# Activations of a quantised gated FFN turned by DMA instead of by TensorE

**Profiler page.** The page is one execution under the profiler, slowest core; times in us unless marked ns, Lnnn a source line. Parts: engine busy times, 40 slices in busy tenths (PEclk is TensorE's granted clock), DMA queues, the critical chain, the costliest instruction groups (busy, mean ns, idle before and its releaser), DMA issues.

```text
span 800.7 us, 18034 instructions
## 1 busy us (share of the span) xinstructions
PE 770.3 (96%) x6401; PEld 634.1 (79%) x6401; DVE 607.5 (76%) x852; ACT 444.0 (55%) x1025; POOL 261.7 (33%) x318
## 2 busy tenths in 40 slices
PE   5898989999999999999999999999999999999998
PEld 4687878888888877897788877897788877888753
DVE  5987987899878954898468964898468964886467
ACT  5687767687766544654446634655446634554323
POOL 3876966354512321221212321221212321111011
PEclk9999999999999999999999999999999999999999
DMA  6585766876666545654555545654565545555342
GB/s 196 172 272 176 225 219 220 296 240 221 211 214 203 184 151 187 222 190 167 189 201 190 182 159 190 216 188 157 187 221 183 183 164 186 170 188 182 124 132 79
DMA packets 37963, 152.90 MB, mean 191 GB/s; under 512 B 3608, under 2 KB 4128, under 8 KB 37920
## 3 DMA queue, kind: packets, MB, share of 16 engines
q1 hardware_dynamic: 37376, 152.06, 55.9%
q10 hardware_dynamic: 544, 0.27, 0.1%
HBM read 130.16 MB, written 22.15 MB: 190 GB/s over the span
## 4 chain that ended last, share of the span: by engine, by line
PE 72%; DVE 6%; issue 1%; DMA 1%; POOL 1%; ACT 1%; DVEq 0%; ACTq 0%; SPq 0%; POOLq 0%
PE Y L1143 11%; PE A L1092 11%; PE A L1095 11%; PE A L1094 11%; PE B L1092 8%; PE B L1095 8%; PE B L1094 8%; DVE h L873 2%; DVE h L839 1%; DMA wslots<-w_scratch 1%; PE X L1040 1%; DVE h L833 1%; PE X L1132 1%; DVE q L887 0%; DVE mpart L852 0%
## 5 line engine op out<-in xcount | busy, mean ns | idle before, releaser
L1092 PE MATMUL A<-xT,wslots 128*128 (+1 forms) x1024 | 280.3, 274 | 8.0 <-ACT snapC L617 5.0
L1094 PE MATMUL A<-xT,wslots 128*128 (+1 forms) x1024 | 280.3, 274 | 0.0
L1095 PE MATMUL A<-xT,wslots 128*128 (+1 forms) x1024 | 280.3, 274 | 0.0
L510 POOL TENSOR_TENSOR snapC<-snapC 128x256 f32<-128x256 f32 x128 | 104.0, 812 | 490.3 <-ACT snapC L617 490.1
L1092 PE MATMUL B<-xT,wslots 128*128 (+1 forms) x768 | 210.4, 274 | 2.3 <-DVE h L833 2.2
L1095 PE MATMUL B<-xT,wslots 128*128 (+1 forms) x768 | 210.2, 274 | 0.0
L1094 PE MATMUL B<-xT,wslots 128*128 (+1 forms) x768 | 210.2, 274 | 0.0
L839 DVE SCALAR_TENSOR_TENSOR h<-h,c_all,g 128x512 f32<-128x512 f32 (+1 forms) x128 | 101.6, 793 | 104.4 <-ACT g L640 103.9
L1092 PEld LDWEIGHTS A<-xT,wslots 128*128 128x128 f16 x1024 | 100.5, 98 | 24.5 <-ACT snapC L617 6.9
L622 ACT ACTIVATE snapPU<-A 128x256 f32<-128x256 f32 x128 | 49.3, 385 | 116.8 <-PE A L1095 112.7
L1094 PEld LDWEIGHTS A<-xT,wslots 128*128 128x128 f16 x1024 | 100.5, 98 | 14.5
(11 more groups left out here) (137 smaller groups left out, 949.4 us busy)
## 6 DMA issues: line engine op xcount, KB each, us to landing
wslots<-w_scratch SPq DMA_DIRECT2D x105, 896.0 KB, 4.6
w_scratch<-wslots SPq DMA_DIRECT2D x15, 896.0 KB, 5.3
wst<-in_L_cond_up_w_dram SPq DMA_DIRECT2D x16, 512.0 KB, 6.6
xin<-in_x_dram SPq DMA_DIRECT2D x8, 1024.0 KB, 7.4
dwb<-in_L_cond_down_w_dram SPq DMA_DIRECT2D x16, 512.0 KB, 4.5
wst<-in_x_dram SPq DMA_DIRECT2D x28, 256.0 KB, 5.3
out_dram<-wst SPq DMA_DIRECT2D x28, 256.0 KB, 2.1
xin<-in_x_dram SPq DMA_DIRECT2D x4, 256.0 KB, 4.4
```

The lines of the kernel that those rows point to most:

```text
L510: pool.tensor_tensor(snapC[:, s % 2, 0:H], snapC[:, s % 2, 0:H], snapC[:, s % 2, H:T], ALU.add)\
L1092: pe.matmul(into, high, xh, start=(start and kp == 0), stop=False, skip_group_check=not start)
L1094: pe.matmul(into, high, xl, start=False, stop=False, skip_group_check=not start)
L1095: mm = pe.matmul(into, low, xh, start=False, stop=last, skip_group_check=not start)
```

**Timings so far.**

- time, median of 3 runs: 803.42 us (803.07 to 803.47)
- time of the profiled execution: 802.51 us
- its span: 800.7 us
- TensorE busy: 770.3 us (96%)
- VectorE busy: 607.5 us (76%)
- ScalarE busy: 444.0 us (55%)
- GpSimd busy: 261.7 us (33%)
- DMA, mean: 191 GB/s
- a weight slot's load (896 KB), issue to landing: 4.6 us

**Reference program.**

```python
scale = cond @ norm_w.T + 1.0
ms = jnp.mean(x * x, axis=-1, keepdims=True)
h = x * (scale[:, None, :] * jax.lax.rsqrt(ms + EPS))
u = h @ up_w.T                                   # up_w: 4096 x 512
val, gate = jnp.split(u, 2, axis=-1)
h = val * jax.nn.gelu(gate, approximate=False)
hq = act_quant(h)                                # by the row's largest value, to -128..127
wq = weight_quant(down_w)                        # to -1, 0, 1
y = hq @ wq.T                                    # down_w: 512 x 2048
return y + x
```

**Modification.** For batches 2 to 7, x is scaled and normalised with the tokens on the partitions (the scale as a row, broadcast over the partitions from DRAM), the block sums and the high and low parts are made there, and two DMAs per batch turn the float16 result, 128 x 7168 bytes each, into the layout that the products read. Batches 0 and 1 are prepared as before. The pairs are quantised in steps 2, 4, 6, 8, 10, 12, 13 and 14 instead of 2 to 9. The core of the diff:

```diff
-    QUANT_FROM = 2
+    QUANT_AT = {2: 0, 4: 1, 6: 2, 8: 3, 10: 4, 12: 5, 13: 6, 14: 7}
...
-    RMS_AT, REFINE_AT, NORMALISE_AT = 4, 5, 5
-    XT_AT = {6: 0, 7: 1, 8: 2, 12: 3}
-    XF_AT = {6: 0, 7: 1, 11: 2, 12: 3}
-    XMIX_AT = {8: 0, 13: 1}
-    XHI_AT = {8: 0, 9: 1, 13: 2, 14: 3}
-    XLO_AT = {8: 0, 9: 1, 13: 2, 14: 3}
+    RMS_AT, REFINE_AT = 4, 5
+    NORMALISE_AT = {5: (0, 1), 7: (2, 3)}
+    XMIX_AT = {8: 0, 11: 1}
+    XHI_AT = {8: 0, 9: 1, 12: 2, 13: 3}
+    XLO_AT = {9: 0, 10: 1, 12: 2, 13: 3}
+    XTURN_AFTER = {13: 0, 15: 1}
...
+        xstage = xf1[:, :].bitcast(F16).rearrange("p (a n) -> p a n", a=2)
...
+            def load_scl(b):
+                row = scl_rows[b:b + 1] if isinstance(b, int) else scl_rows[bass.ds(b, 1)]
+                sp.dma_start(scl_b[:, :], row.to_broadcast([P, D])).then_inc(scl_b_loaded, 16)
+
+            def turn_x(b, kp):
+                sp.wait_ge(xlo_ready, 4 * b + (2 * kp + 2))
+                sp.dma_start_transpose(x_turned(b, kp), xstage[:, :, :].rearrange("p a n -> p (a n)"))\
+                  .then_inc(x_turned_in[kp], 16)
...
-                    sp.wait_ge(xT_psum, KT * b + KT)
+                    sp.wait_ge(xlo_ready, 4 * b + 4)
                     load_x(b + 1)
+                    load_scl(b + 1)
...
                 for s in range(5, 15):
                     load_slot(b, s)
+                    if not final and s in XTURN_AFTER:
+                        turn_x(b + 1, XTURN_AFTER[s])
...
                 load_slot(b, 15)
                 if not final:
+                    turn_x(b + 1, XTURN_AFTER[15])
                     load_slot(b + 1, 4)
...
             def x_mix(b, kp):
+                done = 8 * b + 4 * kp
+                if kp == 0:
+                    pool.wait_ge(xn_ready, TT * b + 2)
+                else:
+                    pool.wait_ge(xlo_ready, 4 * b + 2)
+                b12, b21, b22 = xn_block(kp, 0, 1), xn_block(kp, 1, 0), xn_block(kp, 1, 1)
+                pool.tensor_tensor(x_sum(T3 - T2), b22, b12, ALU.subtract).then_inc(xmix_steps, 1)
+                pool.tensor_tensor(b12, b12, xn_block(kp, 0, 0), ALU.subtract).then_inc(xmix_steps, 1)
+                pool.wait_ge(xmix_steps, done + 2)
+                pool.tensor_tensor(x_sum(0), b22, b12, ALU.subtract).then_inc(xmix_steps, 1)
+                pool.wait_ge(xmix_steps, done + 3)
+                pool.tensor_tensor(x_sum(T4 - T2), b21, x_sum(0), ALU.subtract).then_inc(xmix_steps, 1)
...
+            def x_high_stage(b, kp, cut):
+                act.wait_ge(xmix_steps, 8 * b + (4 * kp + (4 if cut else 2)))
+                if cut == 0:
+                    if kp:
+                        act.wait_ge(x_turned_in[0], 16 * (b - 1))
+                    act.activation(xstage[:, 0, 0:4 * H].rearrange("p (h t n) -> p h t n", h=2, n=P), xn_blocks(kp),
+                                   ACT.Copy).then_inc(xhi_ready, 1)
+                else:
+                    act.activation(xstage[:, 0, 4 * H:NB * H], xsum[:, :], ACT.Copy).then_inc(xhi_ready, 1)
...
+            def normalise_scaled(b, tiles):
+                dve.wait_ge(rstd_ready, b + 1)
+                dve.wait_ge(scl_b_loaded, 16 * (b - 1))
+                for t in tiles:
+                    dve.scalar_tensor_tensor(out=xin[:, t, :], in0=xin[:, t, :], scalar=rstd[:, t:t + 1],
+                                             in1=scl_b[:, :], op0=ALU.mult, op1=ALU.mult).then_inc(xn_ready, 1)
...
-                    if 0 <= s - QUANT_FROM < PAIRS:
+                    if s in QUANT_AT:
...
             def batch(b, first=False, final=False):
-                pe.wait_ge(xlo_ready, 4 * b + 4)
+                if first:
+                    pe.wait_ge(xlo_ready, 4 * b + 4)
+                else:
+                    for kp in range(KP):
+                        pe.wait_ge(x_turned_in[kp], 16 * (b - 1))
...
-                    if not final and s in XT_AT:
-                        transpose_x(b + 1, XT_AT[s])
```

More of the change, by code:

```diff
@@ L120, in gated_ffn_program @@
     SLOT = 2 * NA * KP * P
+    scl_rows = nc.dram_tensor("scl_rows", (B, D), F32, kind="Internal").ap()
     scratch = nc.dram_tensor("w_scratch", (FT - KEPT, P, SLOT), F16, kind="Internal").ap()
@@ L152, in gated_ffn_program @@
         xf1 = sb("xf", [P, NB * H], F32)
+        xsum = sb("xsum", [P, (NB - 4) * H], F32)
+        scl_b = sb("scl_b", [P, D], F32)
+        scl_kb = sb("scl_kb", [KT * B, P], F32)
         ident = sb("ident", [P, P], F32)
@@ L229, in x_part, with x_turned, xn_block, xn_blocks @@
         def x_part(b, part, kp, blk, n):
-            at = b % 2 * (2 * KP * NB * H) + ((part * KP + kp) * NB + blk) * H
+            at = b % 2 * (2 * KP * NB * H) + ((kp * 2 + part) * NB + blk) * H
             return xT[:, bass.ds(at, n * H)]
+        def x_turned(b, kp):
+            at = b % 2 * (2 * KP * NB * H) + kp * 2 * NB * H
+            return xT[:, bass.ds(at, 2 * NB * H)].rearrange("p (j r) -> p j r", r=P)
+        def xn_block(kp, k_half, t_half):
+            k = k_half * KP + kp
+            return xin[:, t_half * KP:(t_half + 1) * KP, k * P:(k + 1) * P]
+        def xn_blocks(kp):
+            return xin[:, :, :].rearrange("p t (h n) -> p h t n", h=2)[:, :, :, kp * P:(kp + 1) * P]
+        def x_sum(i):
+            return xsum[:, i * H:(i + 1) * H].rearrange("p (t n) -> p t n", t=2)
         def xf_of(b, kp):
@@ L288, in gated_ffn_program @@
         xlo_ready = sem("xlo_ready")
+        scl_turned = sem("scl_turned")
+        scl_copied = sem("scl_copied")
+        scl_stored = sem("scl_stored")
+        scl_b_loaded = sem("scl_b_loaded")
+        x_turned_in = [sem(f"x_turned_in{i}") for i in range(KP)]
         w_loaded = [sem(f"w_loaded{i}") for i in range(WSTAGE)]
@@ L448, in _ @@
                     load_dw(1, PIECES + 1)
+                    sp.wait_ge(scl_copied, 1)
+                    sp.dma_start(scl_rows.rearrange("b (k p) -> k b p", p=P),
+                                 scl_kb[:, :]).then_inc(scl_stored, 16)
             sp.wait_ge(w_stored[ring_of(3)], 16 * LOADS[ring_of(3)])
+            sp.wait_ge(scl_stored, 16)
+            load_scl(2)
             batch(1, first=True)
@@ L453, in _ @@
             batch(LAST, final=True)
-            sp.wait_ge(xT_psum, KT * B)
+            sp.wait_ge(xlo_ready, 4 * B)
             load_x(LAST)
@@ L513, in x_mix, with x_mix_second @@
             def x_mix(b, kp):
+                done = 8 * b + 4 * kp
[10 more added lines that the diff above has]
+                pool.tensor_tensor(x_sum(T4 - T2), b21, x_sum(0), ALU.subtract).then_inc(xmix_steps, 1)
+            def x_mix_second(b, kp):
                 f = xf_of(b, kp).rearrange("p (a t) -> p a t", a=NB)
@@ L553, in _ @@
                 if s in XMIX_AT_0:
-                    x_mix(1, XMIX_AT_0[s])
+                    x_mix_second(1, XMIX_AT_0[s])
                 if s + 2 < FT:
@@ L576, in squares @@
                     act.wait_ge(xlo_ready, 4 * b)
+                    if not isinstance(b, int) or b > 2:
+                        act.wait_ge(x_turned_in[KP - 1], 16 * (b - 2))
                 for t in tiles:
@@ L668, in normalise, with x_ahead, x_second_ahead @@
                     act.activation(xin[:, t, :], xin[:, t, :], ACT.Copy, scale=rstd[:, t:t + 1]).then_inc(xn_ready, 1)
[L670 to L676, removed]
+            def x_ahead(b, s):
+                if s in SQUARES_AT:
+                    squares(b, SQUARES_AT[s])
+                if s in XHI_AT:
+                    x_high_stage(b, *divmod(XHI_AT[s], 2))
+            def x_second_ahead(s):
+                if s in SQUARES_AT_0:
+                    squares(1, SQUARES_AT_0[s])
+                if s in XF_AT_0:
+                    x_out(1, XF_AT_0[s])
+                if s in XHI_AT_0:
+                    x_high(1, *divmod(XHI_AT_0[s], 2))
+                if s == FT - 2:
+                    act.wait_ge(scl_turned, 1)
+                    act.activation(scl_kb[:, :], X[0:KT * B, 0:P], ACT.Copy).then_inc(scl_copied, 1)
             def batch(b, first=False, final=False):
@@ L731, in _ @@
                     normalise(1)
-                x_ahead(1, s, SQUARES_AT_0, XF_AT_0, XHI_AT_0)
+                x_second_ahead(s)
                 if s in DW_SUM:
@@ L774, in normalise @@
                 dve.wait_ge(rstd_ready, b + 1)
-                for t in range(2 if is_first(b) else TT):
+                for t in range(2):
                     dve.tensor_scalar(xin[:, t, :], xin[:, t, :], rstd[:, t:t + 1], None, ALU.mult).then_inc(xn_ready, 1)
+            def normalise_scaled(b, tiles):
[4 more added lines that the diff above has]
+                                             in1=scl_b[:, :], op0=ALU.mult, op1=ALU.mult).then_inc(xn_ready, 1)
             def x_mix_first(kp):
@@ L793, in x_low, with x_low_stage @@
                                   x_part(b, 0, kp, blk, n), ALU.subtract).then_inc(xlo_ready, 1)
+            def x_low_stage(b, kp, cut, nth):
```

(30 more changed lines are left out.)

**Effect.** Run time went down by 1.0%.

| | |
|---|---|
| time, median of 4 runs | 794.95 us (793.93 to 795.55), before 803.25 us |
| ratio to before | 0.9900, 95% interval 0.9888 to 0.9912 |
| profiled execution / its span | 794.75 us / 793.0 us |
| TensorE, VectorE, ScalarE, GpSimd busy | 760.6, 608.5, 429.8, 264.5 us |
| DMA, mean | 209 GB/s |

A forecast was written before the change was run, and what follows sets the result against it. TensorE was taken to bound batches 2 to 6, so what leaves it leaves the time: 803.4 - 10.6 = 792.8 us, plus about 1 us for small new waits, gives 794.0 us, range 791.0 to 815.0.

The forecast's parts named there:

- main term: Batches 2 to 6, TensorE: sixteen float32 transposes leave each prepared batch, about 0.44 us per group of four, 10.6 us in six batches.
- some tenths of a microsecond per batch: VectorE, prepared batches: the added cost of normalising with a second factor, for which VectorE was said to have room.
- its quantising is spread, with room for both: VectorE, prepared batches: spreading the quantising fits beside the dearer normalising; no time gained or lost was put on it.
- About 1 us for small new waits: Whole kernel: allowance for new waits, taking the forecast from 792.8 to 794.0 us.
- The slack of the turns: Two transposing DMAs per batch: each has about 14 us before ScalarE or TensorE needs it, against 4.6 us for a plain load.
- The danger I named, turns that take 20 us: ScalarE and TensorE each wait about 6 us per batch, up to 70 us lost, about 830 us; chance of slower 0.24.

**Why the prediction was right.**

The forecast was 794.0 us, and 794.95 us was measured, from 803.25. The sum that gave it was right in its main term. It was wrong in two others, of opposite sign, which nearly cancelled: that the forecast came within 1 us is in part luck.

- The main cause is the one named: TensorE bounds batches 2 to 6 (busy for 95.67 of 96.00 us), and 96 float32 transposes of 0.11 us left it. The forecast was 10.6 us. With dummy transposes of the same number put back into the changed kernel, at the old places, the time was 803.74 us, so that the gain was gone: 9.1 us by the ratios, and an estimated 10.7 us with a correction for a wait of 4.1 us that they shortened to 3.1. This step is shown.
- VectorE's normalising was to cost "some tenths of a microsecond per batch" more, and "its quantising is spread, with room for both" priced the spreading at nothing. Both terms were mis-sized. The normalising costs 1.6 us more per batch (3.3 us for 1.7). The spreading of the quantised pairs, done alone in the kernel before it gave 3.2 us, mostly by ending 2.2 us of short waits of TensorE for VectorE; and without it the rest of the change would have lost: with the pairs packed into steps 2 to 9 the changed kernel takes 814.66 us, 20 us more. VectorE is busy for 4.77 to 4.96 of every 5 us there, from 350 to 365 us, and TensorE waits for it for 14.6 us in all. VectorE's mean of 68.69 in 96 us had hidden that its load lies in half of the steps. Two things make it late: the removed transposes shorten the steps that had them from 5.02 to 4.58 us, and the change adds to VectorE's work. The dummies show the first: in the packed kernel the same 96 transposes cost nothing (813.09 us), and the wait for VectorE halves to 7.1 us. That the rest, against 2.2 us in the kernel before, is the added work is inferred, since no run took that work away alone.
- "About 1 us for small new waits" was too little: one new wait of 4.1 us stands in batch 1, with a stretch at a granted clock of 0.66 around it. With the preparation of batch 2 moved so that little is late there (1.1 us of waiting stays), and nothing else changed, the kernel took 789.25 us, 5.7 us less (5.0 by the ratios). Together: 803.25 - 10.6 - 3.2 + 5.7 = 795.1 us, or 794.4 with the 5.0, where 794.95 was measured. A sum of measured ratios alone says the same: the spreading takes the kernel before to 0.9957, the rest of the change with the transposes left in their places brings that to 1.0014 (4.6 us lost), and taking the transposes out gives 0.9900 (9.1 us won).
- The slack of the turns was misread, though harmlessly. I said that the first could go out behind a slot load, 14 us ahead of its use, and that a turn could take three times the 4.6 us of a plain load. In fact it waits for the last low part of its half, is issued 7 us later, at 375.16, lands in 6.1 us and is used 0.7 us after that. The fault is to read the time of issue from the order on the queue alone, and not from the producer. In batch 1, which has no down products to lengthen its steps, the same order has no slack at all, and that is where the wait came. The second turn's slack was real: put 3.4 us later it cost nothing, and put behind the last output store, so that TensorE waited 3.2 to 3.6 us for it at the start of each of six batches, it made 827.21 us.
- The danger I named, turns that take 20 us, did not come: the pieces are indeed of 256 bytes, by the count of packets, but a turn lands in 6.1 us. Far less than 20 us would have hurt: by the 0.7 us of slack at ScalarE, I estimate that a turn of 7 us would have begun to be felt.

The wait in batch 1 had three ends, one behind the other: GpSimd's block sums ahead of a gate sum, the landing of the first turn, and the landing of the second at the start of batch 2. With the block sums made one step later, which mends the first alone, the kernel took 795.37 us. With the turns left out, which takes away the other two, it took 793.37 us. With the first half of batch 2 also prepared one step earlier, which mends the first two, it took 793.47 us, and only with the second half prepared within one step as well, all three, 789.25 us.

**What to carry to other kernels.**

Work taken from the engine that bounds a stage is worth its full time only if the next engine can follow the shorter steps: add up that engine's work step by step in the stage, and not over the whole span, and spread it before the steps shrink. For an asynchronous transfer count the slack from when its data is made to when its result is used, in each stage with its own step length, above all in the first batch, which has other work in it. And a wait that the trace puts down to one cause may have a second and a third right behind it; if mending the named one gives nothing, look at what ends the wait now.

**What the runs showed of the hardware.**

- A transposing DMA of 0.92 MB (28 blocks of 128 x 128, two bytes) landed in 6.1 us (6.1 to 7.9 over twelve) and held SyncE for 4.2 us, where a plain DMA's rows say 0.32 us; in batch 1 of other kernels here it was up to 6.4 us. The load behind a turn issued at 375.16 went out at 379.45. With nothing else in flight the DMA engines moved 216 GB/s in a turn, and they were full.
- Twelve such turns, some 43,000 small packets, beside slot loads at a DMA share of 0.69, left the median of the slot loads at 4.6 us to landing. Only in batch 1, from 190 to 240 us, a difference shows: 6.4 us (median of eight) with the turns and 5.6 us with the turns left out.
- A wait of 3.4 us of TensorE was followed by matmuls at 0.21 us instead of 0.109 us, at a granted clock of 0.50, and 20.6 us of such waits cost 33.3 us in all. The Trainium skill ("TensorE: Matmul & The Clock Gate", section "Part 1: The HAM clock gate") says that an idle TensorE falls back from 2.4 to 1.2 GHz; the trace agrees, with these two pitches.
- The granted clock in the first 40 us differed between executions of nearly the same code, 0.83 to 1.00, but TensorE's transposes of the maxima in step 1 of batch 1 began at 151.4 to 153.7 us in all the traces: worth 2.3 us at most. The latest is that of the fastest kernel (789.25 us), so its gain doesn't come from there.
